# Moving the product of the selected values from the second to the fourth stretch of the first head group

## The edit

`VS` leaves the second stretch of group 0, where it stood last on TensorE, and `cVS`, which stood last on VectorE, goes with it. In the fourth stretch `VS` stands behind the first `T0` in the list, that of the third stretch, and ahead of `S2`; `cVS` stands behind `C0` of the third stretch and ahead of `S2max`. The work is the same. As banks go round in TensorE's order, the products between the two places use the bank one place earlier in the ring.

```diff
 EXTRA = {
-    "pe": {(0, 0): [("S", "SELT"), ("T0", "KQ"), ("T1", "KS")], (0, 1): [("T0", "VS")]},
-    "dve": {(0, 0): [("M1", "cSELT"), ("M3", "cKQ"), ("C0", "gate")], (0, 1): [("cKB", "cVS")],
+    "pe": {(0, 0): [("S", "SELT"), ("T0", "KQ"), ("T1", "KS")], (0, 3): [("T0", "VS")]},
+    "dve": {(0, 0): [("M1", "cSELT"), ("M3", "cKQ"), ("C0", "gate")], (0, 3): [("C0", "cVS")],
             (1, 0): [("C0", "R5")], (2, 0): [("C0", "R9 R10")], (3, 0): [("C0", "R14")], (3, 1): [("M3", "R15")],
```

## What the kernel has to compute

```python
x = x + attn0(layernorm(x)) + ffn0(layernorm(x))
xn = layernorm(x)
# second layer's attention, 16 heads in 4 groups of 4
idx = sort(top_k(xn @ w_imp, 32))
sel = take(xn, idx)                                   # [B, 32, 128]
ks = rope(sel @ w_selk)
vs = (sel @ w_selv).reshape(B, 32, 16, 32)            # the selected values
a1 = attn(q, k1, v1, causal=True)
a2 = attn(q, ks, vs, causal=False)
a3 = attn(q, kw, vw, causal=True)
x = x + (g0 * a1 + g1 * a2 + g2 * a3) @ w_proj + moe(xn)
```

## The kernel as it stood

| What | Value |
|---|---|
| time, median of 3 runs | 1270.38 us (1268.78 to 1272.57) |
| the profiled execution's own time | 1269.43 us |
| its span in the profile | 1267.1 us |
| TensorE (PE) busy | 1106.8 us, 87% of the span |
| VectorE (DVE) busy | 830.7 us, 66% |
| ScalarE (ACT) busy | 602.3 us, 48% |
| GpSimd (POOL) busy | 364.7 us, 29% |
| the chain that ended last | PE 50%, issue 31%, DVE 11%, POOL 2%, DMA 2%, ACT 1% |

### Its profile

The page is one execution under the profiler, slowest core; times in us unless marked ns, Lnnn a source line. Parts: engine busy times, 40 slices in busy tenths (PEclk is TensorE's granted clock), DMA queues, the critical chain, the costliest instruction groups (busy, mean ns, idle before and its releaser), DMA issues.

```text
span 1267.1 us, 29466 instructions
## 1 busy us (share of the span) xinstructions
PE 1106.8 (87%) x10317; PEld 738.8 (58%) x10317; DVE 830.7 (66%) x1974; ACT 602.3 (48%) x1700; POOL 364.7 (29%) x289
## 2 busy tenths in 40 slices
PE   2768999989966999999977799999997689999898
PEld 2335666665633577676654367666664346677665
DVE  6765667666577476676666746666676675575657
ACT  2523655553352456566235255655524435555542
POOL 2444252200035524410003462350002344414000
PEclk9878999999987999999998699999998879999999
DMA  8600000001200000000210000000021000000002
GB/s 134 124 1 10 2 2 2 2 2 44 68 1 3 8 1 3 2 2 3 58 52 2 9 2 2 1 3 1 10 67 36 1 9 2 2 2 2 2 22 63
DMA packets 45307, 24.02 MB, mean 19 GB/s; under 512 B 20704, under 2 KB 43560, under 8 KB 45136
## 3 DMA queue, kind: packets, MB, share of 16 engines
q1 hardware_dynamic: 40880, 20.31, 7.0%
q10 hardware_dynamic: 4272, 1.70, 0.5%
HBM read 20.93 MB, written 1.40 MB: 18 GB/s over the span
## 4 chain that ended last, share of the span: by engine, by line
PE 50%; issue 31%; DVE 11%; POOL 2%; DMA 2%; ACT 1%; DVEq 0%; SPq 0%; POOLq 0%; ACTq 0%
PE bank L1217 39%; PE bank L1264 9%; DVE probT L708 2%; DVE arena L910 2%; DMA bias<-ext_dram 1%; PE bank L1327 1%; DVE nmax L778 1%; POOL qy L567 1%; POOL og L558 1%; POOL og L560 1%; DVE og L734 0%; DVE rs L624 0%; PE bank L1321 0%; DVE rs L623 0%; DVE p L964 0%
## 5 line engine op out<-in xcount | busy, mean ns | idle before, releaser
L1098 ACT ACTIVATE prob<-bank,nmax 128x128 f32<-128x128 f32 (+3 forms) x512 | 263.2, 528 | 116.8 <-DVE nmax L778 64.1
L1217 PE MATMUL bank<-arena 32*128 32x384 f32 (+3 forms) x3328 | 270.1, 463 | 26.6 <-DVE arena L910 24.2
L778 DVE TENSOR_REDUCE nmax<-bank 128x1 f32<-128x128 f32 (+2 forms) x384 | 172.3, 505 | 130.6 <-PE bank L1217 130.3
L1217 PEld LDWEIGHTS bank<-arena 32*128 32x128 f32 x3328 | 155.1, 193 | 116.7 <-issue 48.7
L1264 PE MATMUL bank<-cst,prob 128*128 128x128 f32 x1280 | 176.4, 278 | 15.1 <-ACT prob L1098 10.3
L1054 ACT ACTIVATE probT<-bank 128x512 f32<-128x512 f32 x176 | 101.8, 599 | 150.9 <-PE bank L1264 150.9
L1264 PEld LDWEIGHTS bank<-cst,prob 128*128 128x128 f32 x1280 | 143.6, 142 | 46.4 <-ACT prob L1098 32.3
L558 POOL TENSOR_TENSOR og<-og 128x512 f32<-128x512 f32 x16 | 20.3, 1268 | 430.9 <-DVE og L734 275.4
L1217 PE MATMUL bank<-xnT,wexp 128*128 128x512 f32 x256 | 115.1, 592 | 0.0
L708 DVE COPY probT<-bank 128x512 f32<-128x512 f32 x144 | 95.9, 684 | 17.9 <-PE bank L1264 17.9
L1098 ACT ACTIVATION_READ_ACCUMULATOR prob<-bank,nmax 128x1 f32 x512 | 105.4, 206 | 0.0
(11 more groups left out here) (270 smaller groups left out, 1722.5 us busy)
## 6 DMA issues: line engine op xcount, KB each, us to landing
wexp<-L_ffn_kernel_gating_EDF SPq DMA_DIRECT2D x32, 128.0 KB, 2.2
wexp<-L_ffn_kernel_up_EDF SPq DMA_DIRECT2D x32, 128.0 KB, 2.2
wexp<-L_ffn_kernel_down_EFD SPq DMA_DIRECT2D x32, 128.0 KB, 2.1
bias<-ext_dram SPq DMA_DIRECT2D x8, 256.0 KB, 10.6
xs<-x_next ACTq DMA_DIRECT2D x4, 256.0 KB, 2.8
out<-x SPq DMA_DIRECT2D x4, 256.0 KB, 3.3
wwink<-L_attn_w_wink SPq DMA_DIRECT2D x3, 256.0 KB, 4.5
wselk<-L_attn_w_selk SPq DMA_DIRECT2D x3, 256.0 KB, 4.4
```

Source lines behind the costliest of these rows:

```text
L778: ins = dve.tensor_reduce(nmax[:, r, k:k + 1], bank[r][:, c0:c0 + w], AX_X, ALU.max, negate=True)
L1098: ins = act.activation(prob[:, r, c0:c0 + w], bank[r][:, c0:c0 + w], ACT.Exp, bias=nmax[:, r, k:k + 1], accum_out=sums[:, g % 2, a, q, r:r ...
L1217: return pe.matmul(out, l, r, start=start, stop=stop, skip_group_check=True)
```

## On the chip

The kernel now needs 1.1% less time.

| | before | after |
|---|---|---|
| time, median of 6 runs | 1268.37 us (1267.33 to 1272.57) | 1255.02 us (1250.65 to 1256.95) |
| profiled execution, its span | 1267.1 us | 1253.1 us |
| TensorE busy | 1106.8 us | 1098.7 us |

The ratio is 0.9885, with a 95% interval of 0.9862 to 0.9908: 13.35 us faster, where 7.3 us had been forecast. TensorE has the same 10317 matmuls in both, yet is busy for 8.1 us less. Busy time that falls while the work stays the same is the first sign that more than a wait has gone.

What follows compares the result with a forecast made beforehand. TensorE was taken to set the pace, in an almost unbroken chain of waits. Each element saves 2.89 - 1.06 = 1.83 us, 7.3 us for four: 1270.4 - 7.3 = 1263.1 us, range 1260.3 to 1266.8.

Steps and rivals of the forecast that it cites:

- The wait: Second stretch: TensorE idle 1.83 us until ScalarE's last copy, of T1, ends; 7.3 us in four batch elements.
- the scores behind it needed nothing but the exponentials: Third stretch: without the product ahead, its scores can start at about 121.3 instead of 124.19, 2.89 us earlier.
- The product's price at its new place: Fourth stretch, behind T0 and ahead of S2: the product's own 1.06 us comes back, with no new wait.
- Nothing behind it is seen to absorb that: Behind the fourth stretch: the net 1.83 us for each element, 7.3 us for four, was to reach the total whole.
- The term for TensorE's clock behind the gaps: TensorE behind its idle times: the forecast's sum held no change of clock, so 0 us.
- The rival: Fifth stretch: VectorE's selected-key work delayed into the maxima, each element losing 1.06 us, 1274.6 us; slower by over 0.3% 0.03.

## Afterwards

### Why the prediction was right in its direction and wrong in its size

The main cause: the product of the selected values held TensorE for 1.83 us in each of four elements, because ScalarE copied out last of all the bank that the product needed. Without that wait each element is 2.1 us shorter, 8.4 us in all, and in the traces three stretches at half clock fewer, at 1.6 to 1.7 us each, bring the rest of the 13.35 us. That the wait carries it is shown: with the wait alone taken away and the product left in place the kernel took 1251.0 us, and with the product moved but the gap put back 1268.8 us, against 1269.2 us before.

- **The wait was named rightly.** Idle TensorE of 7.3 us in four pieces, ended by ScalarE's copy, was the thing to go, and it went from the trace. That the scores behind it needed nothing but the exponentials held too: they start 2.96 us earlier, forecast 2.89.
- **The product's price at its new place was mis-sized.** The forecast took along the 1.06 us that the product cost behind the gap. In the fourth stretch it costs 0.86 us, in the second stretch without the gap 0.85 us (1.88 against 1.03 us from the transposes to the scores). The whole length behind idle time is not what work costs in a running stream: in the trace of after the product's weight load starts at 132.94 us, while the transposes ahead of it run until 133.21, and S2 starts at 133.91, before the product ends at 134.07. The Trainium skill says so in "TensorE: Matmul & The Clock Gate", section "Step-by-step: what each phase is for": weight loads are pulled ahead of matmuls in flight, and one matmul's end overlaps the next one's beginning. The traces agree, by these 0.2 us. That is 2.1 us for each element in place of 1.83, 8.4 in place of 7.3.
- **The step that failed: the sum ended at the fourth stretch.** "Nothing behind it is seen to absorb that" looked for waits that could take the gain back. The term for TensorE's clock behind the gaps was put at nothing, without a reason. The trace of before shows it: five stretches of 3.4 us at 1.2 GHz, one behind the product's gap (scores of 4.56 us in place of 2.87), three behind a 2.07 us gap in the last group, which the change does not touch, one at the start of the second element. After has two. About 5 us of the gain lie there: 1.69, 1.61 and 1.70 us.
- **Not the gap by itself.** The likely tale, that the removed gap had brought the low clock, covers one stretch of five. With the wait taken away, the product left in place and TensorE kept at work there, so that each element was 0.6 us shorter than before, the kernel took 1266.6 us, with half clock behind the 2.07 us gap in all four elements; with 1.5 us less work in each, 6.0 us in all, it took 1251.0 us, with full clock in all four. And with a useless product in that 2.07 us gap the kernel before took 1263.6 us, with no half clock behind it in any element: so the stretches there do cost time, about 1.6 us each by the traces.
- **Whether they come is not decided by the length of the element's work alone.** In the first element, the kernel after and the kernel with the wait alone taken away need the same time from the first product with the one-hot matrix to the end of the 2.07 us gap (149.46 and 149.49 us). The first has half clock behind it, the second full clock. So the 8.4 us follow from the rows, but how many stretches at half clock go with them could not be read from the rows of the change, and in that part another change of the same size may come out otherwise.
- **The rival did not come.** The way to a slower kernel that the forecast gave was that the copy and the later S2 would delay VectorE and with it the fifth stretch; VectorE had 0.91 us to spare in front of S2's reduction.

What stays open: by what rule the same 2.07 us gap is followed by half clock in one element and by full clock in the next. From an element's first product with the one-hot matrix to that of the next, the traces show 309.4, 306.8 and 309.0 us before, 310.5, 307.4 and 307.1 us with the wait's place filled by work, 305.2, 303.8 and 305.3 us after, and 304.0, 303.8 and 303.8 us with the wait alone taken away; the shorter ones have few or no stretches at half clock apart from those ahead of the first scores, but part of the length is these stretches' own. No run moved the 2.07 us gap in time without changing something ahead of it. With that gap filled in both, the kernels before and after took 1263.6 and 1252.0 us, 11.6 us apart, where the spans of their traces are 10.0 us apart; the other 1.6 us are not assigned. The traced execution of the first was the fastest of its eight, 2.5 us below their median.

### What to carry to other kernels

Before moving a product away from a wait, see which copy holds its bank: putting that one copy first on its engine gained as much of TensorE's time here as the move. When a wait of about 2 us on TensorE goes, look through the whole trace for stretches at half clock, behind this gap and behind others: here they came and went with 1.5 us of work in each element, by a rule that the runs do not show, and a small change was worth more than its own rows. A gap that can't be closed may be worth filling with work of no use.

### What the runs showed of the hardware that was not expected

- Gaps on TensorE of 1.83 and 2.07 us were followed, in some elements, by 3.4 us at 1.2 GHz, at a cost of 1.6 to 1.7 us; in other elements the same gaps were followed by full clock. The Trainium skill says in "TensorE: Matmul & The Clock Gate", section "What's actually happening", that the gate is set by how busy the engine has been recently; the traces agree in part: every such stretch began 0.4 to 1.5 us behind the end of an idle time of 1.83 to 2.95 us. But the same 2.07 us gap, behind the same length of its element, was followed by half clock in the first element of after and by full clock in that of the kernel with the wait alone taken away.
- About 1.5 us of useless matmuls in each element, in a place where TensorE was idle, made the kernel before 5.7 us faster.
- The cost of a change was far from its work: 6.0 us of added matmuls (four times 1.50 us) took 15.6 us, with five stretches at half clock in the trace in place of none.
